# Decoder layer: other slots for the cross weights, and three sets of weights converted in other steps

## What was changed

The cross query weights take slot 5 and are loaded in step 0, where the cross value weights were; the cross value weights take slot 0 and are loaded in step 7, where the query weights were. Their chunks are split in slots 5 to 8 of step 7 (the query chunks were split two each in slots 4 and 5). The cross output weights are still loaded in step 7, but split in slots 4, 7, 10 and 13 of step 9 rather than slots 8 to 11 of step 7. Experts 0 and 1 are loaded in step 10 and split in its slots 6 to 13, by VectorE and GpSimd in turn; they were loaded in step 14 and split in its slots 5 to 12, all by GpSimd. Step 10 is written out ahead of the loop over steps. The load of the first gate tiles, in step 14, waits for one more projection. Nothing is computed otherwise.

```diff
--- before.py
+++ after.py
@@ -68,7 +68,7 @@
 
 
 SELF_SLOT = {"k": 1, "q": 0, "v": 2, "o": 3}
-CROSS_SLOT = {"k": 4, "q": 0, "v": 5, "o": 1}
+CROSS_SLOT = {"k": 4, "q": 5, "v": 0, "o": 1}
 EXPERT = 6
 
 
@@ -76,9 +76,9 @@
 
     jobs = []
     for m, slot, eng in (("self_k", 1, "dve"), ("self_q", 0, "dve"), ("self_v", 2, "dve"), ("self_o", 3, "dve"),
-                         ("cross_k", 4, "pool"), ("cross_v", 5, "pool"), ("cross_q", 0, "dve"),
-                         ("cross_o", 1, "pool"), ("e0", EXPERT, "pool"), ("e1", EXPERT + 1, "pool")):
-        jobs += [(m, c, slot, eng) for c in range(KC)]
+                         ("cross_k", 4, "pool"), ("cross_q", 5, "pool"), ("cross_v", 0, "dve"),
+                         ("cross_o", 1, "pool"), ("e0", EXPERT, None), ("e1", EXPERT + 1, None)):
+        jobs += [(m, c, slot, eng or ("dve", "pool")[c % 2]) for c in range(KC)]
     return jobs + [(f"e{e}", c, EXPERT + e, "dve") for e in range(2, NE) for c in range(KC)]
 
 
@@ -87,10 +87,10 @@
 for _c in range(8):
     JOBS_AT[(0, 6 + _c)] = [16 + _c]
 for _c in range(4):
-    JOBS_AT.setdefault((B - 1, 4 + _c // 2), []).append(24 + _c)
-    JOBS_AT[(B - 1, 8 + _c)] = [28 + _c]
+    JOBS_AT[(B - 1, 5 + _c)] = [24 + _c]
+    JOBS_AT[(B + 1, 4 + 3 * _c)] = [28 + _c]
 for _c in range(8):
-    JOBS_AT[(STEPS - 2, 5 + _c)] = [32 + _c]
+    JOBS_AT[(B + 2, 6 + _c)] = [32 + _c]
 
 
 
@@ -1023,12 +1023,12 @@
 
             if i == 0:
                 load_matrix(sp, "cross_k")
-                load_matrix(sp, "cross_v")
+                load_matrix(sp, "cross_q")
             if i == B - 1:
                 sp.wait_ge(qk_full, 4 * B)
-                load_matrix(sp, "cross_q")
+                load_matrix(sp, "cross_v")
                 load_matrix(sp, "cross_o")
-            if i == STEPS - 2:
+            if i == B + 2:
                 sp.wait_ge(v_full, 2 * B)
                 load_expert(sp, 0)
                 sp.wait_ge(o_full, 2 * B)
@@ -1065,7 +1065,7 @@
                 load_tiles(sp, 2)
             if isinstance(i, int) and i == STEPS - 2:
                 sp.wait_ge(v_full, 2 * STEPS)
-                sp.wait_ge(qk_full, 4 * STEPS - 1)
+                sp.wait_ge(qk_full, 4 * STEPS)
                 load_tiles(sp, 0)
                 load_tiles(sp, 1)
 
@@ -1543,7 +1543,8 @@
             step(B - 1, (s, s, s, c), c)
             step(B, (s, s, c, c), c)
             step(B + 1, (s, c, c, c), c)
-            with engine.Fori(B + 2, STEPS - 2) as i:
+            step(B + 2, (c, c, c, c), c)
+            with engine.Fori(B + 3, STEPS - 2) as i:
                 step(i, (c, c, c, c), c)
             step(STEPS - 2, (c, c, c, c), None)
             step(STEPS - 1, (c, c, c, None), None)
```

## The computation

```python
x = layernorm(x + self_attention(x))          # Wq, Wk, Wv, Wo: 512x512, 16 heads of 32, a prior added to the scores
x = layernorm(x + cross_attention(x, ctx))    # causal, over the first 224 rows of ctx
logits = x @ Wg.T + bg                        # 8 experts, the two best are taken
gate_w = softmax(top2(logits))
out = sum(gate_w * (x @ We[e].T + be[e]))     # We: 8 x 512 x 512
return layernorm(x + out)                     # x: 8 batches x 224 rows x 512, float32
```

## Where the time went without the edit

| | |
|---|---|
| median of 3 runs | 898.9 us (889.31 to 899.75) |
| the profiled execution | 893.98 us, span 892.2 us |
| TensorE busy | 749.6 us, 84% of the span |
| VectorE busy | 555.2 us, 62% |
| ScalarE busy | 488.3 us, 55% |
| GpSimd busy | 389.4 us, 44% |

### Its profile

How to read it: one execution, slowest core, us unless ns; L and a number is a source line. 1 busy time by engine, 2 the same in 40 slices (tenths; PEclk the granted TensorE clock), 3 DMA queues, 4 the chain that set the end, 5 groups by cost and what they waited for, 6 DMA issues and landing times. The chain is left out here.

```text
span 892.2 us, 19659 instructions
## 1 busy us (share of the span) xinstructions
PE 749.6 (84%) x5662; PEld 619.9 (69%) x5663; DVE 555.2 (62%) x2198; ACT 488.3 (55%) x1518; POOL 389.4 (44%) x562
## 2 busy tenths in 40 slices
PE   4799999999999989999999999988973379999400
PEld 4588888888888878887888878767541158888300
DVE  4356786776867767777777778657758432212186
ACT  5466767667676766656666566566536023333113
POOL 0065645535455374645636456394615700000371
PEclk9889999999999999999999999989996579999755
DMA  7584565764658775475764756647248545556476
GB/s 216 140 223 121 144 190 125 194 169 122 185 128 227 197 200 147 99 168 134 174 146 108 165 136 158 189 104 197 66 137 329 200 125 162 165 163 168 126 220 213
DMA packets 76931, 146.71 MB, mean 164 GB/s; under 512 B 13667, under 2 KB 38723, under 8 KB 75619
## 3 DMA queue, kind: packets, MB, share of 16 engines
q1 hardware_dynamic: 67346, 122.08, 52.3%
q0 software_dynamic: 4480, 14.68, 5.0%
q10 hardware_dynamic: 5040, 9.18, 2.7%
HBM read 65.37 MB, written 36.24 MB: 114 GB/s over the span
## 5 line engine op out<-in xcount | busy, mean ns | idle before, releaser
L714 ACT ACTIVATE probs<-probs,neg_max 112x224 f32<-112x224 f32 (+1 forms) x512 | 229.2, 450 | 65.3 <-DVE neg_max L801 64.1
L906 POOL TENSOR_TENSOR probs<-probs,recip 112x448 f32<-112x448 f32 x128 | 118.8, 933 | 161.0 <-DVE recip L818 161.0
L801 DVE CUSTOM_DVE_ANT_0 probs<-score_bank,late_bias 112x224 f32<-112x224 f32 (+1 forms) x384 | 126.3, 366 | 85.3 <-PE turn_bank L520 83.3
L903 POOL TENSOR_TENSOR probs<-probs,recip 112x112 f32<-112x112 f32 (+1 forms) x256 | 113.2, 466 | 134.6 <-DVE recip L818 134.6
L423 PE MATMUL proj_bank<-src_x,weights 128*128 128x224 f32 x1152 | 153.7, 286 | 7.2 <-DVE weights L693 4.2
L423 PEld LDWEIGHTS proj_bank<-src_x,weights 128*128 128x128 f32 x1152 | 141.7, 199 | 9.4 <-issue 5.6
L520 PE MATMUL turn_bank<-ident,probs 112*112 112x112 f32 x896 | 130.6, 262 | 10.1 <-DVE probs_t L728 3.5
L728 DVE COPY probs_t<-turn_bank 112x448 f32<-112x448 f32 (+1 forms) x192 | 107.3, 559 | 1.4 <-PE turn_bank L520 1.3
L423 PE MATMUL proj_bank<-experts,xt 128*128 x420 | 106.6, 404 | 0.7 <-DVE xt L1472 0.7
L520 PEld LDWEIGHTS turn_bank<-ident,probs 112*112 112x112 f32 x896 | 93.4, 134 | 14.9 <-issue 6.0
L508 PE MATMUL score_bank<-stack 96*112 96x224 f32 (+1 forms) x512 | 98.8, 275 | 5.1 <-DVE neg_max L801 5.0
(11 more groups left out here) (131 smaller groups left out, 1105.6 us busy)
## 6 DMA issues: line engine op xcount, KB each, us to landing
stack<-qk SPq DMA_DIRECT2D x384, 112.0 KB, 2.3
sorted_rows<-in_x SPq DMA_DIRECT2D x7, 1280.0 KB, 6.9
rows_x<-sorted_rows SPq DMA_DIRECT2D x35, 256.0 KB, 3.1
product_rows<-y_out ACTq DMA_DIRECT2D x35, 256.0 KB, 3.4
raw_expert<-in_experts SPq DMA_DIRECT2D x8, 1024.0 KB, 9.5
values<-values_next SPq DMA_DIRECT2D x32, 224.0 KB, 3.5
x_rows<-rows SPq DMA_DIRECT2D x15, 448.0 KB, 3.4
nat_x<-in_x SPq DMA_DIRECT2D x8, 448.0 KB, 4.1
```

Of the source, the lines that this page charges most:

```text
L714: last = nc.scalar.activation(probs[:, r, qt, 0:w], probs[:, r, qt, 0:w], ACT.Exp, bias=neg_max[:, r, qt:qt + 1], scale=-1.0, accum_out=ro ...
L801: last = nc.vector.tensor_tensor_reduce(probs[:, r, qt, 0:w], score_bank[n % 2][0:T, qt * S:qt * S + w], bias[:, qt, 0:w], -SCALE, -MASKED ...
L903: last = nc.gpsimd.tensor_tensor(probs[:, r, qt, 0:w], probs[:, r, qt, 0:w], recip[:, r, qt:qt + 1].broadcast_to((T, w)), ALU.mult)
L906: last = nc.gpsimd.tensor_tensor(probs[:, r], probs[:, r], recip[:, r, :].rearrange("p (a b) -> p a b", b=1).broadcast_to((T, NT, S)), ALU ...
```

## Forecast, written ahead of the run

TensorE was taken to bound the attention steps. Terms of -7.3 (step 14), +2.5 (step 10), -1.5 and +2 (step 7) summed to -4.3 us, giving 893.5 us, between 886 and 900.

## Measured

Slower: a run takes 0.74% more time than it did.

The changed kernel takes 903.0 us (median of 20 runs, 898.48 to 908.02) against 896.55 us of 20 runs of the kernel before: a ratio of 1.0074, with a 95% interval of 1.0058 to 1.0090. It is 6.5 us slower; the forecast was 893.5 us, from a sum of 4.3 us less. The profiled execution took 904.33 us, with a span of 902.2 us, 10.0 us longer than the profiled span of before.

What follows compares the result with a forecast made beforehand.

Steps and rivals of the forecast that it cites:

- Step 14 gets rid of its excess: Attention step 14: moving the expert load and splits out removes its whole excess over its neighbours, minus 7.3 us.
- Step 10 keeps only 2.5 us of it: Attention step 10: the expert load one slot earlier and only four GpSimd splits leave an excess of 2.5 us.
- Half of the splits on VectorE are cheap there: Step 10: four of the eight expert splits go to VectorE at 0.69 us each, leaving only four on GpSimd.
- The lower clock as the way to the other side: Steps 10 and 7: pipeline breaks lower the clock, costing step 10 7.3 us, step 7 another 4; 903 us.
- The value weights come 2 us late in step 7: Slots 7 and 8 of step 7: the last value chunk's copy and splits come ahead of TensorE, some 2 us lost.
- the output splits leave 1.5 us there: Step 7: cross output splits leave a GpSimd busy 5.69 of 6 us, about 1.5 us gained; the mask stays.
- The output splits cost nothing in step 9: Step 9: the cross output splits, spread over the step, should cost nothing.
- The gate tiles have ten microseconds to spare: Step 14's later load of the gate tiles: about ten microseconds to spare, so it stays off the path.

## Looking back

### Why the prediction was wrong

The forecast was 893.5 us, from a sum of 4.3 us less than before, and the kernel got 6.5 us slower. The main cause is that the cost of splitting the first two experts was moved, not removed: step 14 got 8.6 us shorter and step 10 8.2 us longer (6.1 at least in five profiles with these splits), where 2.5 us were forecast. With the gain gone, other costs decide. Two of them are shown by kernels with and without them: 1.3 us in step 9, from the output splits, and 2.1 in step 15, from the later load of the gate tiles. These four terms make 3.0 us (8.2 - 8.6 + 1.3 + 2.1) of the 6.5; no cause is shown for the other 3.5. The two profiles show more that isn't traced to the change: 2.6 us in the first two steps, 1.5 in steps 6 and 7, 2.1 before the first scatter and 0.7 behind it. With steps 9 and 15 this is 10.3 us, less the 0.4 that the experts' move keeps, of the 10.0 us between the two profiled spans; the medians are only 6.5 us apart.

Each paragraph below begins with a step of the prediction. The length of a step is the time from its first addition of the output projection to the residual to that of the next step, each from one profiled execution. The change has two parts that also ran alone: the experts moved from step 14 to step 10, and the cross part, which is the new order of the cross weights, the output splits in step 9 and the later load of the gate tiles.

**Step 14 gets rid of its excess.** It was sized as 7.3 us: the bias is doubled once in each step, and from step 14 to 15 the distance was 44.3 us where its neighbours had 37.0. Right in direction and about right in size: by the additions step 14 lost 8.6 us (41.72 to 33.09), by the doublings 5.8 (44.3 to 38.5). Neither of the two is 37.0 without the splits, so a neighbour was no true measure of a plain step 14, and that 7.3 lies between the two is luck.

**Step 10 keeps only 2.5 us of it.** This is the step that failed: 8.2 us stayed. It was sized by the wait for the load, of which one slot's later start should leave 4.1 us, and by four splits on GpSimd in place of eight. The wait for the load did fall, to 1.76 us, lower than forecast. But the load was not the main term: step 10 was 8.2 us longer with so short a wait. What the sum left out are eight splits in slots in which GpSimd also makes the normalization factors, a 2.38 us addition to the residual and the mask, and ScalarE the normalization of the rows. With the same splits at four in a step, outside these slots, over steps 10 and 11, both steps together cost 4.1 us in place of 8.2 (6.2 where the clock doesn't fall), and the kernel took 898.46 us against 898.15 of before: a ratio of 1.0012 (0.9992 to 1.0031) where the change has 1.0074 (1.0058 to 1.0090). So most of the loss goes with the way in which the expert splits are placed; the rest of the change, with its own costs, was still in that kernel. Whether the choice of slots or the smaller number in a step did it isn't shown.

**Half of the splits on VectorE are cheap there.** They were counted as 0.69 us each on an engine with room. With all eight on GpSimd step 10 costs 4.7 us over a plain one, and 6.1 to 8.4 in five profiles with the splits on both engines in turn; the kernel took 898.88 us. Where the clock fell for equally long the difference is 1.6 us. VectorE walks its instructions in order, and its split waits for ScalarE's copy of the same chunk: in all five profiles it once stood 3.64 us there. Two waits of TensorE for VectorE, 0.79 and 0.44 us in the changed kernel, are absent with all splits on GpSimd. That these waits are the reason is read from the timelines and not shown by a run of its own.

**The lower clock as the way to the other side.** The prediction named as the strongest way to a slower kernel that waits bring the clock down, that step 10 costs its full 7.3 us and step 7 another 4, and gave 903 us for it. Step 10 did cost that much, but for the most part without the lower clock. TensorE's wait of 2.09 us is the same in five profiles with these splits, and what the clock did behind it is not (granted clock over 8 us that begin within 1 us of the wait's end, excess of step 10 over a plain one):

| kernel | granted clock | excess of step 10, us |
|---|---|---|
| changed kernel, both profiles | 0.57 | 8.2 and 8.4 |
| value chunks one slot earlier | 0.79 | 6.3 |
| only the experts moved | 1.00 | 6.2 |
| the same with the later load of the tiles | 1.00 | 6.1 |

So some 6 us are the price of the splits at full clock, and the lower clock adds about 2. In the changed kernel it is granted 0.57 from 452 to 460 us, the same as from 592 to 600 in the kernel before; in the kernel with only the experts moved it stays up:

```profile
452.00:460.00 8.00, 7.48 (x48) 7.00 (x41) 4.61 (x24) 3.37 (x12) 7.71 (x13) 0.57 0.23 65
```

```profile
592.00:600.00 8.00, 6.51 (x41) 5.42 (x42) 3.44 (x17) 4.00 (x15) 7.71 (x12) 0.57 0.48 129
```

```profile
450.00:458.00 8.00, 6.83 (x67) 5.98 (x68) 5.48 (x25) 5.33 (x19) 7.71 (x12) 1.00 0.32 94
```

Eight microseconds at 0.57 are 3.4 us of full speed lost (8 x 0.43), more than the 2 us by which the step got longer, presumably since TensorE has waits there, in which speed is worth nothing. Finer slices show only 0.50 and 1.00 with mixtures at the edges. By the Trainium skill, TensorE: Matmul & The Clock Gate, section "What's actually happening", these two are 1.2 and 2.4 GHz; the trace agrees that there are two levels. GpSimd is busy 7.71 of 8 us in all three: the prediction read this in step 14 and should have carried it to step 10. Step 7 cost nothing that shows, as told below. That the measured time is 903 too is luck: the 903 started from a median of 898.9 us for the kernel before, which is 896.55 over 20 runs, and step 7's 4 us did not come.

**The value weights come 2 us late in step 7, and the output splits leave 1.5 us there.** TensorE waited 1.9 us for the last chunk, as forecast, but step 7 hardly noticed: in the kernel before, TensorE waited 1.8 us in the same step for GpSimd's probabilities, and that wait is gone. Steps 6 and 7 together took 80.3 to 82.9 us in five profiles with the late chunk, and 81.4 to 83.1 in the four with the old order. In both groups the profiles above 81.5 us are those in which the granted clock fell in these steps. The 1.5 us between the first profile of the changed kernel and that of before is such a difference, and no cost of the change. Where the clock didn't fall, the new order took 80.3 and 81.0 us and the old one 81.4: a gain of 0.4 to 1.1 us for both terms together, where the forecast was a loss of 0.5.

**The output splits cost nothing in step 9.** Wrong: with one chunk in every third slot step 9 is 1.3 to 1.5 us longer in all six profiles of kernels that have them there, and not in the other four. What step 7 gained came back.

**The gate tiles have ten microseconds to spare.** Wrong in its object. The tiles did come in time, but the 2 MB went out right ahead of the copies of query and key, and ScalarE's first gate split waits for the last of those, since it writes over their buffers. With the experts moved and nothing else, step 15 took 22.27 us; with the later load of the tiles added, 26.30, and ScalarE waited 4.79 us for the copies. The kernel before had a shorter wait of this kind: step 15 took 24.10 us, and ScalarE waited 2.8 us. In the changed kernel ScalarE waited 4.9 us and the step took 26.18, 2.1 us more. In the whole time this one wait stayed within the spread.

**What stays open.** With only the experts moved, steps 10, 14 and 15 together took 98.3 us against 102.5 before, 4.2 less, and still the whole kernel was no faster (897.92 us against 896.52, a ratio of 1.0022, 0.9999 to 1.0044). Every kernel other than the one before took 120.5 to 124.6 us to the first addition, and the kernel before 119.2 and 118.8. The new order of the loads in these steps isn't the cause, or not alone: with only the experts moved, nothing in these steps is changed, and they took 122.1 us, and 122.4 with the later load of the tiles. Most of the difference arises between 78 and 98 us, where ScalarE waits 5.0 us for the copies of query and key in the changed kernel and 4.2 and 3.9 us before. One of these copies took up to 3.5 us to land there, and 2.6 at most before. Why wasn't found. The 2 us before the first scatter come and go: this stretch took 24.1 to 24.2 us in both profiles of the kernel before, with the cross part alone, with the expert part alone, and in the kernel with the value chunks one slot earlier, which has the whole rest of the change; it took 25.6 to 26.2 in the others. Its cause wasn't found either.

### What to carry to other kernels

A saving read from the step that work leaves must be weighed against a full price in the step that it enters; count there, slot by slot, what each in-order engine already has, and put the new pieces where nothing else is due. A piece that waits for another engine can cost less on the slower engine, if that one has less urgent work behind it: here all splits on GpSimd, at 1.28 us each, were cheaper for the step than half of them on VectorE at 0.69. And measure more than one profile of each kernel before a difference of a microsecond or two is put down to the change: a stretch that nobody touched moved by more than 3 us here. When a transfer is delayed, look at what stands behind it in the same queue, not only at who reads it.

### What the runs showed of the hardware

A tiny VectorE operation can take as long as the GpSimd operation beside it. In the timeline of the kernel after, step 10:

```profile
442.75 1.29 POOL L693 TENSOR_TENSOR experts<-raw_expert,experts 128x512 fp32r<-128x512 f32 x1
442.76 1.30 DVE L810 TENSOR_SCALAR row_sum<-row_sum 112x2 f32<-112x2 f32 x1
```

And all instructions of that line (ns, shortest, median and longest):

```profile
L810 DVE TENSOR_SCALAR row_sum<-row_sum x128: 155/164/2330, 344.5 to 649.8; 112x2 f32<-112x2 f32 x128
```

The operation on 112x2 values, 164 ns in the median, took 1.30 us and ended 0.02 us after GpSimd's split; the longest took 2.33 us. Six of the 128 began beside GpSimd's addition to the residual; these took 2.02 to 2.33 us and each ended 0.03 us after it. VectorE's own split at 451.56 took 1.17 us instead of 0.68 beside a GpSimd split that ended at 452.17: it ended at 452.73, as if it had begun at 452.05. Not every GpSimd operation holds it: the six that began beside the one that turns the mask from uint8 into float32 (line 932) took 0.16 to 0.26 us. By the Trainium skill, SBUF — State Buffer, section "Who interferes with whom", the two engines share a port pair; a tensor_scalar in its two-port mode, or a VectorE operation with two operands in SBUF beside a GpSimd one that reads there, has to wait for the whole instruction that came first. The trace agrees, to about a tenth of a microsecond, beside the split and the addition; beside the operation of line 932 it shows no such wait. So a split moved from GpSimd to VectorE isn't moved out of GpSimd's way.
